# One load of x, transposed by TensorE; bias rows spread by products; the down weights' sum moved behind up(1,1)

**Profile.** The page is one execution under the profiler, slowest core; times in us unless marked ns, Lnnn a source line. Parts: engine busy times, 40 slices in busy tenths (PEclk is TensorE's granted clock), DMA queues, the critical chain, the costliest instruction groups (busy, mean ns, idle before and its releaser), DMA issues.

```text
span 223.9 us, 3918 instructions; the slowest of 8 cores (218.3 to 223.9 us)
## 1 busy us (share of the span) xinstructions
PE 196.8 (88%) x1531; PEld 140.7 (63%) x1531; DVE 135.6 (61%) x267; ACT 106.2 (47%) x217; POOL 56.7 (25%) x59
## 2 busy tenths in 40 slices
PE   6578799999999999998898996888989888889990
PEld 6455557667666776776696664664554444569990
DVE  2445866249629293599566988987897000155544
ACT  2066413142323144167486558496786899432210
POOL 1010000002101040562051550069999200010003
PEclk9999958899999999999999999999999999999998
DMA  3999999998779999000000493000000000000001
GB/s 82 232 244 293 266 353 271 293 305 288 212 205 317 335 322 365 11 0 0 0 3 1 80 382 152 0 0 0 3 1 3 3 0 3 0 0 3 0 0 47
DMA packets 7937, 28.42 MB, mean 127 GB/s; under 512 B 1008, under 2 KB 2480, under 8 KB 5616
## 3 DMA queue, kind: packets, MB, share of 16 engines
q1 hardware_dynamic: 7920, 28.19, 41.3%
HBM read 27.92 MB, written 0.26 MB: 126 GB/s over the span
## 4 chain that ended last, share of the span: by engine, by line
PE 59%; DVE 19%; DMA 8%; ACT 5%; SPq 4%; issue 2%; POOL 1%; POOLq 0%; DVEq 0%
PE PS L1024 15%; DVE NM L909 9%; DMA ring<-in_genT 8%; PE PS L985 8%; PE PS L1043 7%; PE PS L1264 5%; PE PS L1433 5%; PE PS L1196 5%; PE PS L1065 3%; ACT PT L658 3%; PE PS L1389 2%; SPq L328 2%; PE PS L1161 2%; PE PS L1055 1%; DVE st L819 1%
## 5 line engine op out<-in xcount | busy, mean ns | idle before, releaser
L909 DVE TENSOR_REDUCE NM<-PS 128x1 f32<-128x512 f32 (+1 forms) x64 | 40.5, 684 | 5.8 <-PE PS L1196 5.3
L658 ACT ACTIVATE PT<-PS 128x512 f32<-128x512 f32 x64 | 33.7, 615 | 5.6 <-PE PS L1264 5.1
L554 ACT ACTIVATE HID<-PS,st 128x512 f32<-128x512 f32 x16 | 11.0, 686 | 36.5 <-PE PS L1024 32.4
L1024 PE MATMUL PS<-upH,HH 128*128 128x512 f32 x64 | 23.2, 446 | 4.9 <-ACT upH L546 4.9
L813 DVE SCALAR_TENSOR_TENSOR HID<-PS,st,HID 128x512 f32<-128x512 f32 x16 | 12.0, 748 | 22.1 <-PE PS L1024 22.1
L377 POOL TENSOR_SCALAR st<-st 128x4 f32<-128x4 f32 (+2 forms) x8 | 1.5, 192 | 85.6 <-ACT junk L471 27.5
L1024 PE MATMUL PS<-upH,HL 128*128 128x512 f32 x64 | 21.3, 416 | 0.0
L1264 PE MATMUL PS<-PT,VS 128*32 128x256 f32 x256 | 18.4, 387 | 3.2 <-ACT OTS L644 2.1
L1024 PE MATMUL PS<-upL,HH 128*128 128x512 f32 x64 | 21.0, 410 | 0.0
L1196 PE MATMUL PS<-KS,QS 64*128 64x256 f32 (+1 forms) x96 | 15.7, 374 | 5.4 <-DVE NM L909 4.4
L1024 PEld LDWEIGHTS PS<-upH,HH 128*128 128x128 f32 x64 | 11.8, 206 | 10.6 <-issue 8.9
(11 more groups left out here) (198 smaller groups left out, 399.2 us busy)
## 6 DMA issues: line engine op xcount, KB each, us to landing
ring<-in_genT SPq DMA_DIRECT2D x16, 1024.0 KB, 8.3
RAW<-in_upT SPq DMA_DIRECT2D x4, 512.0 KB, 10.7
ghRaw<-in_ghT SPq DMA_DIRECT2D x4, 512.0 KB, 7.5
XTR<-in_xT SPq DMA_DIRECT2D x2, 512.0 KB, 14.3
X<-in_x SPq DMA_DIRECT2D x2, 512.0 KB, 18.5
downRaw<-in_downT SPq DMA_DIRECT2D x1, 1024.0 KB, 15.3
ooRaw<-in_outT SPq DMA_DIRECT2D x1, 1024.0 KB, 10.2
qkvRaw<-in_qkvT SPq DMA_DIRECT2D x1, 768.0 KB, 9.1
```

The lines of the kernel that those rows point to most:

```text
L554: nc.scalar.activation(HID[:, t % 2, half * W:(half + 1) * W], PS[:, (2 * u) % 3, :], ACT.Gelu, scale=rs0[:, t:t + 1]).then_inc(gelu_made, 1)
L658: nc.scalar.activation(PT[:, e % PTS, :], PS[:, exp_bank(e), :], ACT.Exp, scale=0.25).then_inc(exp_made, 1)
L909: nc.vector.tensor_reduce(dst, src, AX.X, ALU.max, negate=True).then_inc(s1_read[bank], 1)
L1024: mm = nc.tensor.matmul(PS[:, n % 3, :], (HH, HL)[a][c][:, k, cols], (upH, upL)[b_][:, k, w:w + W], start=(a, b_, k) == (0, 0, 0), stop=(b ...
```

**Starting point.**

| | before |
|---|---|
| median of 3 runs | 226.99 us (225.48 to 227.19) |
| profiled execution | 225.91 us, span 223.9 us on the slowest core (218.3 to 223.9) |
| busy PE / DVE / ACT / POOL | 196.8 / 135.6 / 106.2 / 56.7 us |
| HBM read | 27.92 MB |
| DMA busy share, 40 slices | 3999999998779999000000493000000000000001 |
| PEclk, 40 slices | 9999958899999999999999999999999999999998 |
| chain that ended last | PE 59%, DVE 19%, DMA 8%, ACT 5% |

**Reference program.**

```python
# layer 0: conditioned RMS norm, gated MLP, ternary down weights, 8-bit activations
scale = cond @ norm_w.T + 1.0
h = x * (scale[:, None, :] * rsqrt(mean(x * x) + EPS))
val, gate = split(h @ up_w.T)                    # up_w: (2048, 256)
h = val * gelu(gate)
y = act_quant(h) @ weight_quant(down_w).T        # weight_quant: scale = 1 / mean(|down_w|)
x = y + x
# layer 1: adapter whose weights are generated from the condition
Wd_b = Wd + 0.1 * (cond @ Wdd.T + bdd)           # Wdd: (128 * 256, 64), "the generator"
Wu_b = Wu + 0.1 * (cond @ Wdu.T + bdu)
x = x + relu(x @ Wd_b.T + bd) @ Wu_b.T + bu      # bu: one of the two bias rows
# layer 2: attention and a gated MLP whose output has the bias row out_b
# layer 3: layer norm and a conditioned bias
```

**Change tried.** Transposed x is no longer loaded (2 loads of 128 x 1024 floats, 512 KB each). TensorE transposes the loaded x into PSUM in turn_x, and the split into HH and HL reads PSUM; one of the four first high halves is made by ScalarE. The bias rows bu and out_b, before spread to 128 partitions by a broadcasting DMA (128 KB each), are loaded as one row of 1 KB each and spread by products with ones, evicted by ScalarE. sum_down, condition_rows, the remaining condition columns and the generator's first piece come behind up(1,1).

```diff
@@ -305,9 +306,6 @@
 
         @block.sync
         def _(sp):
-            def load_xt(c):
-                sp.dma_start(XTR[:, c, :, :], xT[:, :, c * W:(c + 1) * W]).then_inc(ld_xt[c], 16)
-
             def load_x(c):
                 sp.dma_start(X[:, 4 * c:4 * c + 4, :], x[:, 4 * c:4 * c + 4, :]).then_inc(ld_x[c], 16)
 
@@ -323,24 +321,20 @@
 
             sp.dma_start(cond1[:, :], condT).then_inc(ld_cond, 16)
             sp.dma_start(smallSB[:, 0:D], smallW[:, 0:D]).then_inc(ld_scale, 16)
-            load_xt(0)
+            load_x(0)
             for s in range(4):
                 sp.dma_start(RAW[:, s, :, :], upT[:, :, UPCOL[s]:UPCOL[s] + W]).then_inc(ld_up[s], 16)
-                if s == 1:
-                    load_x(0)
             sp.dma_start(downRaw[:, :, :], downT).then_inc(ld_down, 16)
             sp.dma_start(smallSB[:, D:], smallW[:, D:]).then_inc(ld_small, 16)
+            for n, t_ in enumerate((bu, outb)):
+                sp.dma_start(ROWS[0:1, D * n:D * n + D], t_).then_inc(ld_brow, 16)
             for d in range(2 * PIECES):
                 load_gen(d)
                 if d == 2:
-                    load_xt(1)
-                if d == 3:
                     load_x(1)
                 if d == 6:
                     load_base()
                 if d == 9:
-                    for t_, s_ in ((buB, bu), (outbB, outb)):
-                        sp.dma_start(t_[:, :], s_.partition_broadcast(P).rearrange("p a n -> p (a n)")).then_inc(ld_rows, 16)
                     sp.dma_start(bdv[:, :], bd).then_inc(ld_rows, 16)
             sp.dma_start(qkvRaw[:, :, :], qkvT).then_inc(ld_qkv, 16)
             for i in range(3):
@@ -483,7 +476,7 @@
             def relu(u):
                 act.wait_ge(dn_mm, u + 1)
                 if u == 0:
-                    act.wait_ge(ld_rows, 48)
+                    act.wait_ge(ld_rows, 16)
                 src = PS[:, L1_BANKS[u][0], 0:width[u]]
                 if u == 0:
                     nc.scalar.activation(RH[u][:, :], src, ACT.Relu, bias=bdv[:, 0:1])
@@ -561,6 +554,10 @@
                 nc.scalar.activation(QTS[:, v % 2, :, :].rearrange("p f n -> p (f n)"), PSB[:, 0:FF],
                                      ACT.Copy).then_inc(qt_read, 1)
 
+            act.wait_ge(scale_ready, 1)
+            act.wait_ge(xt_mm, KD)
+            nc.scalar.activation(HH[0][:, 1, :], PS[:, XT_BANKS[0][1], :], ACT.Copy,
+                                 scale=VEC[:, 1:2]).then_inc(hh_made, 1)
             up_halves(0)
             up_halves(1)
             mean_squares(0)
@@ -570,9 +567,8 @@
                 gelu(t, 0)
                 if t == 1:
                     act.wait_ge(bc_mm, 1)
-                    for n, t_ in enumerate((alphaA, alphaF, l3add)):
-                        nc.scalar.activation(t_[:, :], PS[:, 6 + n // 2, D * (n % 2):D * (n % 2) + D],
-                                             ACT.Copy).then_inc(bc_read, 1)
+                    for t_, bank, half in ((alphaA, 6, 0), (alphaF, 6, 1), (l3add, 7, 0), (buB, 7, 1), (outbB, 4, 1)):
+                        nc.scalar.activation(t_[:, :], PS[:, bank, D * half:D * half + D], ACT.Copy).then_inc(bc_read, 1)
                 gelu(t, 1)
                 if t == 0:
                     act.wait_ge(ld_down, 16)
@@ -709,10 +705,14 @@
             dve.wait_ge(scale_ready, 1)
 
             def split_xt(c):
-                dve.wait_ge(ld_xt[c], 16)
                 for k in range(KD):
-                    link(nc.vector.tensor_scalar(HH[c][:, k, :], XTR[:, c, k, :], VEC[:, k:k + 1], None, ALU.mult))
-                    last = nc.vector.scalar_tensor_tensor(HL[c][:, k, :], XTR[:, c, k, :], VEC[:, k:k + 1],
+                    dve.wait_ge(xt_mm, KD * c + k + 1)
+                    src = PS[:, XT_BANKS[c][k], :]
+                    if (c, k) == (0, 1):
+                        dve.wait_ge(hh_made, 1)
+                    else:
+                        link(nc.vector.tensor_scalar(HH[c][:, k, :], src, VEC[:, k:k + 1], None, ALU.mult))
+                    last = nc.vector.scalar_tensor_tensor(HL[c][:, k, :], src, VEC[:, k:k + 1],
                                                           HH[c][:, k, :], ALU.mult, ALU.subtract)
                 last.then_inc(xt_split, 1)
 
@@ -998,8 +998,26 @@
                                           cond1[0:C, :], start=True, stop=True)
                 return mm
 
+            def turn_x(c):
+
+                pe.wait_ge(ld_x[c], 16)
+                if c == 0:
+                    pe.wait_ge(consts_made, 1)
+                else:
+                    pe.wait_ge(down_ready, 1)
+                    pe.wait_ge(bc_read, 5)
+                    pe.wait_ge(vec_ready, 1)
+                for k in range(KD):
+                    for i in range(4):
+                        mm = nc.tensor.transpose(PS[:, XT_BANKS[c][k], P * i:P * i + P],
+                                                 X[:, 4 * c + i, P * k:P * k + P], identF[:, :])
+                    mm.then_inc(xt_mm, 1)
+
             def condition_rows():
 
+                pe.wait_ge(ld_brow, 32)
+                for n, bank in enumerate((7, 4)):
+                    nc.tensor.matmul(PS[:, bank, D:2 * D], ones[0:1, :], ROWS[0:1, D * n:D * n + D], start=True, stop=True)
                 pe.wait_ge(condB_made, 1)
                 pe.wait_ge(ld_small, 16)
                 for n in range(3):
@@ -1049,8 +1068,7 @@
                 if t >= 1:
                     pe.wait_ge(qt_read, t)
                 else:
-                    pe.wait_ge(consts_made, 1)
-                    pe.wait_ge(bc_read, 3)
+                    pe.wait_ge(bc_read, 5)
                 for f in range(FT):
                     mm = nc.tensor.transpose(PSB[:, P * f:P * f + P], QB[:, t % 2, P * f:P * f + P], identB[:, :])
                 mm.then_inc(qt_mm, 1)
@@ -1277,15 +1295,19 @@
             pe.wait_ge(ld_scale, 16)
             condition(range(2)).then_inc(scale_mm, 1)
             warm_up(WARM[1])
+            turn_x(0)
             for t in range(6):
                 up(t, 0)
+                if t != 1:
+                    generate_next(GEN_AT[t][0])
+                up(t, 1)
                 if t == 1:
                     sum_down()
                     condition_rows()
-                generate_next(GEN_AT[t][0])
-                up(t, 1)
-                if t == 1:
                     condition(range(2, 10)).then_inc(vec_mm, 1)
+                    generate_next(GEN_AT[t][0])
+                if t == 2:
+                    turn_x(1)
                 if t == 5:
                     turn_x1(0)
                 if t >= 1:
```

More of the change, by code:

```diff
@@ L67 @@
 X2_BANK = 1
+XT_BANKS = ((6, 7), (3, 5))
 TURN5_BANKS = (4, 6)
@@ L175, in build @@
         QTS = at("QTS", [P, 2, FT, P], BF16, hid_r + 12 * KB)
-        XTR = at("XTR", [P, NC, KD, W], F32, xh_r)
+        ROWS = at("ROWS", [1, 2 * D], F32, xh_r)
         HH = [at(f"HH{c}", [P, KD, W], F32R, xh_r + 8 * KB * (c + 1)) for c in range(NC)]
@@ L264, in build @@
         ld_x = [sem(f"ld_x{i}") for i in range(NC)]
-        ld_xt = [sem(f"ld_xt{i}") for i in range(NC)]
+        xt_mm, ld_brow, hh_made = sem("xt_mm"), sem("ld_brow"), sem("hh_made")
         ld_up = [sem(f"ld_up{i}") for i in range(4)]
@@ L406, in _ @@
             nc.gpsimd.memset(KT[:, 0:4, :, RANK + 1:SLOT].bitcast(F32), 0.0).then_inc(kt_ones, 1)
-            gp.wait_ge(ld_rows, 48)
-            gp.wait_ge(bc_read, 3)
+            gp.wait_ge(bc_read, 5)
             nc.gpsimd.tensor_tensor(abF[:, :], alphaF[:, :], outbB[:, :], ALU.mult)
```

**Forecast.** TensorE was taken as the bound, behind loads with full DMA engines early, gapless from about 45 us. Gains of 1.8, 2.8 and some 2 us, less 0.9 and 0.5, net about 5.2: 221.8 us, range 218.5 to 225.2.

**Effect.** New time over old: 0.9932, so faster.

The changed kernel takes 225.01 us (median of 20 runs, 223.18 to 227.40), the kernel before beside it 227.14 us, 2.1 us more. The ratio is 0.9932 with a 95% interval of 0.9911 to 0.9953, that is 1.5 us less, clear of noise; ratios and mean spans are taken over the fast runs alone, since in a slow one the cores of a die are granted a lower clock and take longer. The time lies at the upper edge of the predicted range (225.2); of the predicted gain of 5.2 us 1.5 to 2.1 came.

The account below looks back on a forecast made before the run.

Parts of the forecast that it names:

- The down weights land 1.8 us earlier, with 0.5 MB less ahead of them: Queue before the down weights: at some 290 GB/s, 0.5 MB less is 1.8 us, landing near 22.2 instead of 24.00.
- And 2.8 us more from running the second half of tile 1 in the gap: While TensorE waits for the down weights, it runs the second half of the second up tile: 2.8 us gained.
- Some 2 us from the low clock: Behind the down weights' wait the granted clock was 0.76 and 0.56; part of that loss, some 2 us, was claimed back.
- The third tile's start, 41.48, taken as typical: Start of the third up tile before the change, 41.48 us, expected to move to 34 to 36.
- The costs: On TensorE: two groups of eight transposes, the first mostly hidden, so 0.9 us; spread of the bias rows 0.5 us.
- No generator piece late, everything behind moves with it: Behind the third tile: generator pieces mostly there in time, loads ending 4.3 us earlier; all behind, attention included, moves too.
- The way to slower, bunched small products keep the clock low: Behind tile 1: condition products and five evictions keep the clock low, pieces arrive late: about 229 us; slower had chance 0.06.

**Why the prediction was wrong in size.**

The forecast was 221.8 us, 5.2 us less; measured were 225.0 us against 227.1 beside it, 2.1 us less by these medians and 1.5 us by the ratio of 0.9932. The direction was right, the size was not.

The main cause of the measured gain is the loads that no longer stand ahead of the up weights and the down weights: TensorE is idle for less time before the third up tile, and nothing behind matters but that tile's start. In the mean of the eight cores its idle time from 5 us to there fell from 6.81 to 3.60 us, that is by 3.2; half of it lies before 20 us, where the last two loads of up weights land 1.9 and 2.7 us earlier (17.0 to 15.1 and 20.5 to 17.8). TensorE's busy time there grew by 0.9: two groups of products came in (eight transposes and the spread of two bias rows, 1.0 and 1.1 us), the generator's products and the transposes of the quantised tile took 1.2 more, at half clock behind the row of small products (the sum, the spread, the condition's rows and columns), the wide up products took 2.0 less (15.6 to 13.6), and several small groups together 0.4 less. So the third tile starts 2.3 us earlier (38.92 to 36.58). With the new loads and the sum and condition rows back in their old place it started at 36.10, and the mean span was 220.41 us as against 220.27 with both and 221.8 before: the loads alone give the gain in the mean core. Behind that tile the second eight transposes give back 0.75 to 0.9 us, and from the last generator product to the end both kernels take 133.4 us.

Point by point:

- **The down weights land 1.8 us earlier, with 0.5 MB less ahead of them.** Right, even low: they land 2.6 us earlier in the mean (25.3 to 22.7), and in the other executions at 24.5 with the old loads and 21.6 to 22.7 with the new ones.
- **And 2.8 us more from running the second half of tile 1 in the gap.** This is the step that failed. Both terms draw on one gap, in which TensorE was idle for 1.25 us in the core that the forecast was read from, and for 1.97 us in the mean from 20 us to the third tile, not for 4.6. With the loads changed and the old place of the sum it shrank to 0.54 us, with the order changed alone to 0.83, with both to 0.37. The two were added; they share. The half tile did run there, without a wait above 0.4 us in seven of the eight cores, but on top of the new loads the order brought the third tile no earlier (36.10 without it, 36.58 with it). With the absolute sum put behind the gelu, so that no up product waits for the down weights, the ratio was 0.9935, against 0.9932 without that.
- **Some 2 us from the low clock.** Got on the wide up products (2.0 us less), and more than half of it lost again behind the row of small products (1.2 us more). From 5 us to the third tile the half clock stood for 7.7 us in the mean before and for 8.1 after. Before, it stood behind the sum in the slowest core alone, from 27.6 to 34.4 us; in the seven others it had ended by 28.2. After, it stood behind the row in seven of eight cores, and 16 instructions of the generator took up to 1.94 us there instead of 1.07. With the eight two-column products made 64 columns wide, at almost the same time (1.89 us), the half clock was gone in seven cores, the third tile started 1.2 to 1.9 us earlier and the mean span was 1.0 to 1.1 us shorter. That is the part of the 2 us that the change itself gave away.
- **The third tile's start, 41.48, taken as typical.** It was the slowest core's. The mean of the eight cores was 38.92.
- **The costs.** 0.9 for the transposes behind the third tile: right (with the second chunk of transposed x loaded instead it took 49.3 us from the third tile to the last piece against 50.2). The first eight, mostly hidden behind the up weights' load: not so. The first up weights land at 10.1 us in both kernels' mean, but the first up product starts at 12.83 instead of 11.44. In six of eight cores TensorE waits 1.88 to 1.93 us behind the transposes, until VectorE has split x or ScalarE, which makes one of x's high halves first, has split the up weights. In two of these six it then has no wait above 0.4 us up to the third tile, so that the late start is carried through. No run took it away, so its price stays open. 0.5 for the spread of the bias rows: too small by half, 1.13 us; with the broadcasting DMAs back the span was 0.6 us shorter.
- **No generator piece late, everything behind moves with it.** Right: one wait of 0.4 us on one core. But the last piece landed only 1.3 us earlier (86.3 to 85.0), not 4.3.
- **The way to slower, bunched small products keep the clock low:** half seen. It happened, and cost about 1 us of span instead of turning the sign; the pieces did not come late.

On the clock, the Trainium skill, in "TensorE: Matmul & The Clock Gate", section "HAM oscillation — how this bites in real kernels", says that a wait for a DMA between groups of products can let the next group start at the lower clock. The trace before agrees in core 4: behind waits of 5.30 and 3.03 us, for up weights that had just landed and been split, the products started at half clock (0.50 granted from 14 to 18 and from 22 to 25 us).

```profile
13.73 1.19 PE L1024 MATMUL PS<-upH,HH 128*128 128x512 f32 x2 [5.30 <-ACT upH L546]
...
21.92 1.19 PE L1024 MATMUL PS<-upH,HH 128*128 128x512 f32 x2 [3.03 <-ACT upH L546]
```

In the changed kernel, run a second time, the fall came at 29.4 us on core 0, with TensorE busy for 3.00 of 3.00 us from 27 us on by the profile and within the two-column products, so there it was no wait.

Open: what else than these products it takes. In the kernel before, the same eight stood alone and were followed by half clock in one of eight cores, with the new loads and the old place of the sum in none, with the new order and the old loads in two. And with the eight moved behind the third tile's first half the fall stayed in all eight cores, around a wait of 1.67 us. The 0.81 too is open: four variants that keep the new order and most of the new loads were granted it for 4 to 9 us on one chip, two kernels with one part of the change alone on the same chip never, and the changed kernel itself in two executions never, the second of them on another chip than the variants.

**What to carry to other kernels.**

Before adding up gains that all end in one engine's wait, measure that engine's idle time in that wait, on every core: it is the most that they can give together there. Take the baseline from all cores, not from the slowest, whose losses may be its own. When a transposed load is replaced by transposes, look at when the first product that needs them starts, not only at how long they take. And when small products are gathered into one row to clear the path, look at the granted clock behind the row: making them wider can be cheaper than moving them.

**What the runs showed of the hardware.**

- Eight products of two columns (16 instructions) take 1.84 us at full clock and of 64 columns 1.89 us. At the end of a row of one-row and 64-row products the first were followed by half clock in seven and eight of eight cores (two executions), the second in one.
- Two products with a single row of weights and 256 columns took 1.13 us, three with 64 rows 1.56: a spread of one row is not cheap for being one row.
- The granted clock stood at 0.81 for 4 to 9 us, in four to eight of the cores, in the profiles of four variants; pairs of 512-column products then followed each other at 0.52 us instead of 0.46.
